# Row sums in two PSUM places in turn, and one tile of squares turned in every step

### What is the reference?

```python
def _L0_xattn_ref(query, kv, Wq, Wg, bg, Wkv, Wo):
    ...
    q = query @ Wq.T
    gate = jax.nn.sigmoid(query @ Wg.T + bg)
    kvp = kv @ Wkv.T
    k, v = jnp.split(kvp, 2, axis=-1)
    q = _feature_map(q.reshape(B, L, H, hd).transpose(0, 2, 1, 3))
    k = _feature_map(k.reshape(B, S, H, hd).transpose(0, 2, 1, 3))
    ...
    kv_summary = jnp.einsum('bhsd,bhse->bhde', k, v)
    k_sum = k.sum(axis=-2)
    z = 1.0 / (jnp.einsum('bhld,bhd->bhl', q, k_sum)[..., None] + EPS)
    attn = jnp.einsum('bhld,bhde->bhle', q, kv_summary) * z
    ...
    return out        # attn * gate @ Wo.T
x = x + _L0_xattn_ref(_layernorm(x, axis=-1), ctx_2048, ...)
x = x + _L0_ffn_ref(_layernorm(x, axis=-1), ...)         # 8 experts, top 2
x = x + _L1_xattn_ref(_layernorm(x, axis=-1), ctx_2048, mask)
x = x + _L1_ffn_ref(_layernorm(x, axis=-1), ...)
```

### Which lines change?

`ps_t` becomes one tensor of two banks, in the shape of `ps_g`. Its banks serve as the second place for sums: from the second pair on, the first batch of a pair sums in `ps_t`, the second in `ps_g`; both batches of the first pair stay in `ps_g`. The wait ahead of a batch's first sums is then for the copy of the batch before the last. In VectorE's program the turning of squares, which was one tile, two tiles and none in steps 0, 1 and 2 of every three, is one tile, nine ahead, in every step.

```diff
--- before.py
+++ after.py
@@ -113,20 +113,24 @@
         den = sb("den", [P, DC, P])
         ag = sb("ag", [P, DC, P])
 
-        ps_t = [pb(f"ps_t{i}", [P, 512]) for i in range(2)]
+        ps_t = pb("ps_t", [P, DC, 512])
         ps_k = [pb(f"ps_k{i}", [P, 512]) for i in range(2)]
         ps_g = pb("ps_g", [P, DC, 512])
         ps_x = pb("ps_x", [P, 512])
         ps_y = pb("ps_y", [P, 512])
 
         def t_view(J):
-            return ps_t[J % 2][:, :].rearrange("p (c k s) -> p c k s", c=2, k=DC)
+            return ps_t[:, J % 2, :].rearrange("p (c k s) -> p c k s", c=2, k=DC)
 
         def k_view(J, rows=SP_):
             return ps_k[J % 2][0:rows, :].rearrange("p (c d) -> p c d", c=2)
 
         x_view = ps_x[:, :].rearrange("p (k d) -> p k d", k=DC)
         y_view = ps_y[:, :].rearrange("p (k n t) -> p k n t", k=DC, n=2)
+
+        def g_view(p, h):
+
+            return ps_g if h == 1 or isinstance(p, int) and p == 0 else ps_t
 
         def w_view(i):
 
@@ -345,12 +349,15 @@
                 J = p * JP + j
                 pe.wait_ge(flo_done, J + 1)
                 pe.wait_ge(clo_done, J + 1)
-                if j % NJ == 0 and not (isinstance(p, int) and p == 0 and j == 0):
-                    pe.wait_ge(g_copied, p * 2 + j // NJ)
+                if isinstance(p, int) and p == 0:
+                    if j == NJ:
+                        pe.wait_ge(g_copied, 1)
+                elif j % NJ == 0:
+                    pe.wait_ge(g_copied, p * 2 + j // NJ - 1)
                 for c in range(2):
                     for k in range(DC):
                         ks_ = slice(k * P, (k + 1) * P)
-                        last = split_matmul(nc, ps_g[:, k, 0:GW], (fk_hi[:, j % 2, c, ks_], fk_lo[:, j % 2, c, ks_]),
+                        last = split_matmul(nc, g_view(p, j // NJ)[:, k, 0:GW], (fk_hi[:, j % 2, c, ks_], fk_lo[:, j % 2, c, ks_]),
                                             (mem["ctx_hi"][:, j % 3, c, :], mem["ctx_lo"][:, j % 3, c, :]),
                                             j % NJ == 0 and c == 0, j % NJ == NJ - 1 and c == 1)
                 last.then_inc(g_done, 1)
@@ -503,11 +510,12 @@
                     act.wait_ge(g_done, J - 1)
                 nc.scalar.activation(fk_hi[:, j % 2], fk[:, j % 2], ACT.Copy).then_inc(fhi_done, 1)
 
-            def copy_sums(b):
+            def copy_sums(p, h):
+                b = p * 2 + h
                 act.wait_ge(g_done, b * NJ + NJ)
                 if not (isinstance(b, int) and b == 0):
                     act.wait_ge(kv_ready, b)
-                nc.scalar.activation(gsum[:, :, :], ps_g[:, :, 0:GW], ACT.Copy).then_inc(g_copied, 1)
+                nc.scalar.activation(gsum[:, :, :], g_view(p, h)[:, :, 0:GW], ACT.Copy).then_inc(g_copied, 1)
 
             def copy_sumsT(b):
                 act.wait_ge(gT_done, b + 1)
@@ -542,11 +550,11 @@
                             nc.scalar.activation(var_eps[:, :], var_eps[:, :], ACT.Sqrt).then_inc(root_ready, 1)
                     if not first:
                         if j == 0:
-                            copy_sums(p * 2 - 1)
+                            copy_sums(p - 1, 1)
                         elif j == 1:
                             copy_sumsT(p * 2 - 1)
                     if j == NJ:
-                        copy_sums(p * 2)
+                        copy_sums(p, 0)
                     elif j == NJ + 1:
                         copy_sumsT(p * 2)
                     elif j == NJ + 3:
@@ -572,7 +580,7 @@
             feature_high(0, 0)
             key_exp(0, 1)
             over_pairs(act, body)
-            copy_sums(B - 1)
+            copy_sums(NP - 1, 1)
             copy_sumsT(B - 1)
 
         @block.vector
@@ -700,9 +708,8 @@
                         query_features(p)
                     if not (last and j + 1 >= JP):
                         feature_low(p, j + 1)
-                    for n in {0: (9,), 1: (9, 10)}.get(j % UJ, ()):
-                        if not (last and j + n >= JP) and not by_hand(p, j + n):
-                            turn_squares(p, j + n)
+                    if not (last and j + 3 * UJ >= JP) and not by_hand(p, j + 3 * UJ):
+                        turn_squares(p, j + 3 * UJ)
 
             for u in range(4):
                 nc.vector.memset(ctx_in[u][P - Q:P, :, :], 0.0).then_inc(row_pad, 1)
```

### What does the profiler show before the change?

One profiled execution on the slowest core, in us unless ns is written; L12 is line 12 of the kernel. 1 busy time (PEld: TensorE's weight loads), 2 busy tenths in 40 slices (PEclk: granted clock), 3 DMA queues, 4 the chain that ended last, 5 costly groups with the idle time before them and its releaser, 6 DMA issues. The chain is left out here.

```text
span 1577.0 us, 35734 instructions
## 1 busy us (share of the span) xinstructions
PE 1423.7 (90%) x11191; PEld 1246.8 (79%) x11191; DVE 1257.0 (80%) x2992; ACT 1027.6 (65%) x2154; POOL 675.5 (43%) x952
## 2 busy tenths in 40 slices
PE   7899999999999999999528999999988899999995
PEld 6898989989889999899528999999984555655562
DVE  5888878788887878888688999999955677777774
ACT  5777778787778787777418777777744444444341
POOL 3354444454544545445345444444424333333321
PEclk9999999999999999999658999999998999999997
DMA  7677777777777777775054767677657576667730
GB/s 170 167 219 199 211 203 209 206 198 207 204 210 195 216 199 213 202 208 145 13 185 156 236 214 225 221 220 229 199 138 169 121 183 159 158 152 179 180 90 9
DMA packets 166517, 284.57 MB, mean 180 GB/s; under 512 B 13076, under 2 KB 122988, under 8 KB 166473
## 3 DMA queue, kind: packets, MB, share of 16 engines
q1 hardware_dynamic: 157209, 268.82, 61.5%
q0 software_dynamic: 3552, 9.70, 3.1%
q10 hardware_dynamic: 5712, 5.51, 1.0%
HBM read 227.36 MB, written 56.62 MB: 180 GB/s over the span
## 5 line engine op out<-in xcount | busy, mean ns | idle before, releaser
L264 POOL TENSOR_TENSOR ctx_lo<-ctx_first,ctx_hi 125x512 fp32r<-125x512 f32 x192 | 238.3, 1241 | 392.4 <-ACT ctx_hi L496 392.3
L55 PE MATMUL ps_k<-wk_hi,cT_hi 128*128 128x256 f32 x768 | 230.2, 300 | 20.7 <-POOL cT_lo L272 14.7
L55 PE MATMUL ps_g<-ctx_hi,fk_hi 125*128 125x258 f32 x768 | 222.6, 290 | 27.6 <-ACT gsum L510 17.1
L610 DVE TENSOR_TENSOR fk_lo<-fk,fk_hi 125x512 fp32r<-125x512 f32 x192 | 176.6, 920 | 58.2 <-ACT fk_hi L504 54.8
L56 PE MATMUL ps_g<-ctx_lo,fk_hi 125*128 125x258 f32 x768 | 217.1, 283 | 0.0
L57 PE MATMUL ps_g<-ctx_hi,fk_lo 125*128 125x258 f32 x768 | 216.9, 282 | 0.0
L56 PE MATMUL ps_k<-wk_lo,cT_hi 128*128 128x256 f32 x768 | 215.3, 280 | 0.0
L57 PE MATMUL ps_k<-wk_hi,cT_lo 128*128 128x256 f32 x768 | 215.2, 280 | 0.0
L504 ACT ACTIVATE fk_hi<-fk 125x512 fp32r<-125x512 f32 x192 | 120.4, 627 | 143.8 <-DVE fk L604 143.8
L1151 POOL CAST wo_hi<-wo 128x256 fp32r<-128x256 f32 x231 | 110.2, 481 | 174.6 <-PE ps_h L57 174.4
L55 PEld LDWEIGHTS ps_g<-ctx_hi,fk_hi 125*128 125x128 f32 x768 | 145.2, 189 | 37.0 <-ACT gsum L510 22.0
(11 more groups left out here) (315 smaller groups left out, 4168.4 us busy)
## 6 DMA issues: line engine op xcount, KB each, us to landing
ctxT<-squares SPq DMA_DIRECT2D x240, 192.0 KB, 3.1
cT_in<-ctxT SPq DMA_DIRECT2D x60, 768.0 KB, 4.4
ctx_first<-in_ctx SPq DMA_DIRECT2D x63, 672.0 KB
wi<-in_L_ffn_Wi SPq DMA_DIRECT2D x21, 1408.0 KB, 7.5
wo<-in_L_ffn_Wo SPq DMA_DIRECT2D x21, 1408.0 KB, 9.0
ctx_second<-in_ctx SPq DMA_DIRECT2D x24, 896.0 KB
c_ctx<-in_ctx SPq DMA_DIRECT2D x24, 896.0 KB
rows_out<-ex_y ACTq DMA_DIRECT2D x21, 256.0 KB, 7.4
```

The source lines that it names most:

```text
L55: nc.tensor.matmul(out, lhs[0], rhs[0], start=start, stop=False)
L264: nc.gpsimd.tensor_tensor(mem["ctx_lo"][:, j % 3, :, 0:D], rows(j), mem["ctx_hi"][:, j % 3, :, 0:D], ALU.subtract).then_inc(clo_done, 1)
L610: nc.vector.tensor_tensor(fk_lo[:, j % 2], fk[:, j % 2], fk_hi[:, j % 2], ALU.subtract).then_inc(flo_done, 1)
```

### What were the times without the change?

| | before |
|---|---|
| median of 3 runs | 1578.58 us (1578.28 to 1580.42) |
| profiled execution, time | 1578.74 us |
| profiled execution, span | 1577.0 us |
| TensorE (PE) busy | 1423.7 us, 90% |
| VectorE (DVE) busy | 1257.0 us, 80% |
| ScalarE (ACT) busy | 1027.6 us, 65% |
| GpSimd (POOL) busy | 675.5 us, 43% |

### Faster or slower?

Run time went down by 1.3%.

| | before | after |
|---|---|---|
| median | 1579.12 us (1578.28 to 1580.42, 4 runs) | 1557.78 us (1557.17 to 1560.01, 4 runs) |
| ratio, 95% interval | | 0.9867 (0.9850 to 0.9884) |
| span of the profiled execution | 1577.0 us | 1556.0 us |
| TensorE busy | 1423.7 us | 1414.9 us |
| VectorE busy | 1257.0 us | 1275.1 us |

The change saved 21 us, all of it in the linear attention: the first matmul of `ps_y` with `kv` starts at 73.0 us before and at 72.4 after, the last at 759.7 before and at 738.2 after. That is 686.7 us against 665.8 us, 20.9 less, of 21.0 in the span.

The account below looks back on a forecast made before the run. TensorE was taken to bound the linear attention. Gains of 17, some 9 and 2 us make 28 us, less a quarter; 1578.6 - 21 to 25 was given as 1555 us, range 1540 to 1571.

Parts of the forecast that it names:

- What sets the pace: Linear attention: TensorE paces, idle only about 40 us of the 660 us window; about 43 us is the most to gain.
- The wait for the copy of the sums, priced at 17 us: TensorE in linear attention: a second place for sums removes 28 waits of 0.6 us for ScalarE's copy, about 17 us.
- The even turning, priced at 9 to 11 us: Moving a transposed tile to step 2 cuts TensorE's 0.98 us low-part wait by 0.6, 15 times: 9 us, plus 2 us.
- chain from the late features of step 2 to TensorE's wait for the low part: Step 1's four transposes (1.41 us) delay features; ScalarE idles 2.08 us, GpSimd runs late, TensorE waits 0.98 us per pair.
- The quarter taken off for waits that come back: Linear attention: a quarter off 28 us, as VectorE and ScalarE are busy and an earlier TensorE meets their results sooner.
- Later stores and fetches: Squares' stores leave one step, under 4 us, later; the fetched tiles should still be there in time.
- the other case: Later last tiles delay store and fetch, so transposed context waits for DMA, 1 us per 60 units: about 1590 us; slower 0.05.

### Why was the prediction right in its time and wrong in its reasons?

The main cause of the 21 us is the even turning: with it alone in the kernel before, the time was 1558.95 us, a ratio of 0.9866 (0.9850 to 0.9883), and the whole change has 0.9867. The second place for the sums gave nothing: alone, it took 1579.85 us beside 1580.2 us for the kernel before, a ratio of 1.000 (0.999 to 1.001).

**What sets the pace.** The prediction said that TensorE does, because it is idle for only 40 us of the 660 us window and its four waits are that idle time. This step failed. The four waits do add up to the idle time (40.3 us; for 15 pairs that is 42 us and not 43), but TensorE had slack at the turn of a batch: with the second place alone and 160 more matmuls at 0.117 us (18.7 us of work) put where the wait for the copy had been, the kernel took 1581.68 us beside 1580.62 us. By the traces VectorE and ScalarE in turn set the pace. In every step ScalarE needs VectorE's features (`fk`) for the high part, and VectorE needs ScalarE's high part and exponentials (`ek`); each runs its program in order, so time lost by the one that is behind is lost by both. That this exchange paces is read from the waits; that the order of VectorE's work alone moves the time, with TensorE's program untouched, is measured (1558.95 us beside 1580.2). VectorE's timeline before, from step 4 to step 6, and below it ScalarE's wait for the features in it (start us, us, engine, line, operation, [idle before <- releaser]):

```profile
412.63 0.69 DVE L610 TENSOR_TENSOR fk_lo<-fk,fk_hi 125x512 fp32r<-125x512 f32 x1
413.24 1.42 DVE L595 STREAM_TRANSPOSE squares<-ctx_first 128x256 f32<-128x256 f32 x4
414.58 0.65 DVE L604 SCALAR_TENSOR_TENSOR fk<-ps_k,ek 125x512 f32<-125x512 f32 x1
415.93 0.69 DVE L610 TENSOR_TENSOR fk_lo<-fk,fk_hi 125x512 fp32r<-125x512 f32 x1 [0.70 <-ACT fk_hi L504]
417.08 0.69 DVE L604 SCALAR_TENSOR_TENSOR fk<-ps_k,ek 125x512 f32<-125x512 f32 x1 [0.46 <-ACT ek L487]
418.61 0.77 DVE L586 TENSOR_TENSOR cT_lo<-cT_in,cT_hi 128x512 fp32r<-128x512 f32 x1 [0.83 <-ACT cT_hi L479]
```

```profile
415.26 0.63 ACT L504 ACTIVATE fk_hi<-fk 125x512 fp32r<-125x512 f32 x1 [2.07 <-DVE fk L604]
```

The two tiles turned at the end of step 4 (1.42 us) stand ahead of the features that open step 5, while ScalarE waits for these features, 2.07 us in this trace. Then VectorE, which turns no tile in step 5, waits for ScalarE three times. After, in the same steps:

```profile
401.29 0.69 DVE L618 TENSOR_TENSOR fk_lo<-fk,fk_hi 125x512 fp32r<-125x512 f32 x1
401.89 0.76 DVE L603 STREAM_TRANSPOSE squares<-ctx_first 128x256 f32<-128x256 f32 x2
402.58 0.65 DVE L612 SCALAR_TENSOR_TENSOR fk<-ps_k,ek 125x512 f32<-125x512 f32 x1
403.93 0.89 DVE L618 TENSOR_TENSOR fk_lo<-fk,fk_hi 125x512 fp32r<-125x512 f32 x1 [0.70 <-ACT fk_hi L511]
404.74 0.76 DVE L603 STREAM_TRANSPOSE squares<-ctx_first 128x256 f32<-128x256 f32 x2
405.43 0.65 DVE L612 SCALAR_TENSOR_TENSOR fk<-ps_k,ek 125x512 f32<-125x512 f32 x1
406.60 0.79 DVE L594 TENSOR_TENSOR cT_lo<-cT_in,cT_hi 128x512 fp32r<-128x512 f32 x1 [0.53 <-ACT cT_hi L486]
```

```profile
403.26 0.63 ACT L511 ACTIVATE fk_hi<-fk 125x512 fp32r<-125x512 f32 x1 [1.42 <-DVE fk L612]
```

The features come 0.66 us sooner behind the low part of step 4 (402.58 - 401.29 = 1.29 us against 414.58 - 412.63 = 1.95 us), ScalarE waits 1.42 us for them instead of 2.07, and the second tile lies where VectorE was idle: the 0.46 us are gone and 0.83 us are 0.53. From `fk_lo` of step 4 to `cT_lo` of step 6 it is 5.31 us instead of 5.98. Over the whole stage VectorE's three waits for ScalarE fell from 114.6 to 72.9 us.

**The wait for the copy of the sums, priced at 17 us.** The second place for the sums was to give back the 28 waits of 0.6 us for the copy. The waits were read rightly and their removal foreseen rightly, but it was worth 0 us. With the second place alone, TensorE waits 14.4 us for the residual and 17.1 us for GpSimd's low part, and its four waits are 39.6 us where they had been 40.3 (80 to 740 us). The copy came late because ScalarE did: with the even turning alone, and one place for the sums, the wait of the matmuls is gone too (the weight load's is 3.6 us, of 21.4). The Trainium skill, "Perfetto Trace Analysis", section "Matmuls" under "Optimizing Tensor Performance", says that independent matmul groups should rotate through PSUM banks so that one's evacuation overlaps the next one's matmuls. The trace after shows that overlap: ScalarE copies `ps_t` from 405.47 to 406.05 us, and TensorE begins the next sums in `ps_g` at 405.88. The ratio of 1.000 shows that here it buys no time, since the engine that it frees is not the one that paces.

**The even turning, priced at 9 to 11 us.** This term was too small by half (alone, it gave 21 us) and its way was another. It was to come from TensorE's 0.98 us wait for GpSimd's low part, once in a pair, behind steps 1 and 2; that wait was 14.7 us before and still 13.2 after. With the second tile moved only out of steps 4 and 10 into 5 and 11 the kernel took 1563.26 us beside 1580.62, that is 17.4 of the 21 us, and the wait stayed at 14.5 us. The prediction had looked at step 1, one of the two bursts (steps 1 and 7) that give only the remaining 4 us or so. The traces show where a part of that gain went: one `tensor_scalar` of `ks` in each batch became longer (`ks` are the batch's sums of the keys, which VectorE spreads over a mask in steps 2 and 8, ahead of the features; `kv` is the same for the products). VectorE's and GpSimd's timelines of the kernel after:

```profile
390.64 0.70 DVE L626 TENSOR_SCALAR ks<-head_mask,gsum 128x128 f32<-128x128 f32 x1
...
391.46 0.27 DVE L626 TENSOR_SCALAR ks<-head_mask,gsum 128x128 f32<-128x128 f32 x1
...
412.82 1.03 DVE L626 TENSOR_SCALAR ks<-head_mask,gsum 128x128 f32<-128x128 f32 x1
```

```profile
390.06 1.20 POOL L268 TENSOR_TENSOR ctx_lo<-ctx_first,ctx_hi 125x512 fp32r<-125x512 f32 x1 [0.75 <-ACT ctx_hi L503]
...
412.58 1.20 POOL L268 TENSOR_TENSOR ctx_lo<-ctx_first,ctx_hi 125x512 fp32r<-125x512 f32 x1 [1.29 <-ACT ctx_hi L503]
```

The first `ks` ends at 391.34 and 413.85, each within 0.08 us of the end of GpSimd's subtraction (391.26 and 413.78); the second, with GpSimd idle, takes 0.27 us. Before, the second tile pushed `ks` to 402.44, behind the end of GpSimd's subtraction at 402.40. So 0.44 (0.70 - 0.26) of the 0.65 us (1.41 - 0.76) that the move frees in step 2 are spent in this wait, and in step 8 the 0.67 us (1.03 - 0.36) take all of it. The prediction's chain from the late features of step 2 to TensorE's wait for the low part was right even so. In the changed kernel with the features made before `ks`, the wait fell from 13.2 to 1.3 us and the time to 1547.73 us. In that kernel `ks` is also short again (15.7 us in sum, of 35.0), so order and length aren't separated.

**The quarter taken off for waits that come back.** The prediction took a quarter off its 28 us, since an earlier TensorE would meet the next results sooner. Some waits came back (5.3 us for the residual), but the term has no base: there was nothing on TensorE to give back. Nor does the sum keep to it: 28 us less a quarter are 21 us and 1557.6 us, and the forecast of 1555 us takes off a sixth. The terms were 17 us for what gave nothing and 9 to 11 us for what gave 21. That the predicted 1555 us lie near the measured 1557.8 us is luck: the two errors nearly cancel, and the deduction made up most of the rest.

**Later stores and fetches.** The last tile of a unit is turned one step later, and the prediction expected the fetched tiles to be there in time all the same. That was right. After, ScalarE waits for a fetched tile once, 0.9 us, and VectorE three times for a store, 0.6 us in sum. The squares are stored in 2.5 us from 394.58 and the fetch is issued at 399.79. The time named for the other case, 1590 us at 1 us for each of 60 units, doesn't follow from its terms: 60 us on top of 1555 are 1615 us.

### What carries over to other kernels?

A busy share of 94%, as TensorE has in this stage, and a full list of waits don't make an engine the one that paces. Put work into its waits (or take the largest away) and see whether the time moves; where other engines wait for each other in every step, look for the bottleneck in that loop, by which of them is idle in one step and late in the next. Work that no one waits for soon, such as turning tiles nine steps ahead, belongs in the steps where its engine is idle, one piece at a time. Removing a buffer's wait is worth only what stands behind it: here another wait stood there.

### What did the runs show of the hardware that was not expected?

- VectorE's `fk_lo` (two inputs in SBUF) and `ks` (`tensor_scalar` from SBUF to SBUF) end only after a GpSimd subtraction that began before them. `fk_lo` (125x512) takes 0.69 us alone and up to 1.7 us beside one: the `fk_lo` of 388.34 ends at 389.86, 0.55 us after the GpSimd instruction of 388.01 (389.31), which is most of its own length. `ks` (128x128) takes 0.27 us alone and 0.70 to 1.03 us beside one, and ends 0.08 us after it. `kv`, with one input in PSUM, keeps its 0.24 to 0.29 us. Where `fk_lo` begins first, GpSimd is the one that becomes longer: 1.63 us for the subtraction of 401.40, behind the `fk_lo` of 401.29, and 1.20 us alone. The Trainium skill, "SBUF — State Buffer", section "Who interferes with whom", states this: a VectorE instruction with two SBUF inputs contends with a GpSimd instruction that reads SBUF, one in a two-port mode contends with GpSimd as well, and whichever is issued first keeps the shared ports for its whole length while the other is blocked. These traces agree in both orders of issue; in which mode `ks` runs they don't show.

```profile
388.34 1.52 DVE L618 TENSOR_TENSOR fk_lo<-fk,fk_hi 125x512 fp32r<-125x512 f32 x1 [0.92 <-ACT fk_hi L511]
```

```profile
388.01 1.30 POOL L276 TENSOR_TENSOR cT_lo<-cT_in,cT_hi 128x512 fp32r<-128x512 f32 x1
...
401.40 1.63 POOL L268 TENSOR_TENSOR ctx_lo<-ctx_first,ctx_hi 125x512 fp32r<-125x512 f32 x1 [2.62 <-ACT ctx_hi L503]
```

- Thus moving work on VectorE changes the length of other instructions on it: with the same instructions its busy time rose by 18.1 us in the change. The groups that grew are `ks` by 15.2 us, `fk_lo` by 7.1 us and the squares by 6.6 us (four in a row take 1.41 us, two 0.76 us). Records of neighbouring instructions overlap a little, so the groups add up to more than the 18.1 us. With `ks` behind the features its busy time was 1254.0 us, below the 1257.0 of before.
